# A two-layer transformer kernel: weights' low parts in four GpSimd subtractions, with a reordered start, layer change, bridge and Sinkhorn tail

### Which function is being tuned?

```python
x = x + _L0_xattn_ref(_layernorm(x, axis=-1), ctx_4096, L0_xattn_Wq, L0_xattn_bq, ...)
x = x + _L0_ffn_ref(_layernorm(x, axis=-1), ...)
x = x + _L1_xattn_ref(_layernorm(x, axis=-1), ctx_4096, ctx_4096, pos_BxS2, mask_BxSxS2_ik0, ...)
x = x + _L1_ffn_ref(_layernorm(x, axis=-1), ...)

# attention of layer 1
q = q * cos + _rotate_half(q) * sin
k = k * cos + _rotate_half(k) * sin
scores = jnp.einsum('bhqd,bhkd->bhqk', q, k) / jnp.sqrt(jnp.float32(D))
attn = jax.nn.softmax(jnp.where(mask == 0, -1e9, scores), axis=-1)
x = jnp.einsum('bhqk,bhkd->bhqd', attn, v) ... @ Wo

# feed-forward part of layer 1
x_norm = x * jax.lax.rsqrt(jnp.mean(x * x, axis=-1, keepdims=True) + RMS_EPS)
Z = ((x_norm @ W_res.T).reshape(B, T, n, n) + H_res_base) / tau
for _ in range(50):
    u = -jax.nn.logsumexp(Z + v[..., None, :], axis=-1)
    v = -jax.nn.logsumexp(Z + u[..., :, None], axis=-2)
H_res = exp(Z + u[..., :, None] + v[..., None, :])
```

### Which lines change?

- GpSimd's subtraction for the query and output weights is done by four instructions of 128x512 in place of one of 128x2048.
- The start of layer 0: the tokens are loaded ahead of the weights and the context, their normalization and transposes are done ahead of the key and value products, the value product's last pass stands behind the first query product, and the rotary tables are gathered and turned later and in parts (cosines in step 0, sines in step 1, written by ScalarE).
- The change of layers: two rotary products (places 0 and 1) are started inside the last normalization; in step 0 VectorE takes the sine products of places 1 and 4 straight from PSUM, and GpSimd subtracts them; the query weights of step 0 are split by columns in four parts; in step 1 the value product goes ahead of the scores, in a bank of its own.
- Layer 1's last steps: PE transposes `x` itself in place of `x` minus its mean, and the mean's share is taken from the logits by column sums of the mixing weights; the output weights' split of the bridge is done at the place of the other steps, and the one of step 14 ahead of the query weights' split; the loops of two over steps 11 to 14 are written out.
- The Sinkhorn rounds of the last four tiles: a renewal's logarithm, exponential and sums are made beside two more rounds on the old matrix, and the switch to the new one is one product on the factors.

```diff
             def split_lo(raw, hi, lo, hi_done, sets, done):
                 pool.wait_ge(hi_done, sets)
-                pool.tensor_tensor(lo[:], raw[:], hi[:], ALU.subtract).then_inc(done, 1)
+                if hi is wq_hi or hi is wo_hi:
+                    for c in range(KC - 1):
+                        pool.tensor_tensor(lo[:, c, :], raw[:, c, :], hi[:, c, :], ALU.subtract)
+                    pool.tensor_tensor(lo[:, KC - 1, :], raw[:, KC - 1, :], hi[:, KC - 1, :], ALU.subtract).then_inc(done, 1)
+                else:
+                    pool.tensor_tensor(lo[:], raw[:], hi[:], ALU.subtract).then_inc(done, 1)
...
+            for t in range(HT):
+                sp.dma_start(x[:, t, :], x_of[:, t, :]).then_inc(x_in[t], 16)
             load_w(*qkv_loads(0)[1], 0, None)
             for c in range(KC):
                 sp.dma_start(rot[:, c, :], ctx_of[:, c, half(0)]).then_inc(ctx_in[c], 16)
             load_w(*qkv_loads(0)[2], 0, None)
-            for t in range(HT):
-                sp.dma_start(x[:, t, :], x_of[:, t, :]).then_inc(x_in[t], 16)
             load_w(*qkv_loads(0)[0], 0, None)
...
+                norm_turn(0, (0, 1))
+                hi_hi(key_bank, wk_hi, wk_hi_done)
+                norm_turn(0, (2, 3))
+                hi_hi(values_bank, wv_hi, wv_hi_done)
+                hi_lo(key_bank, wk_hi)
+                lo_hi(key_bank, wk_lo, wk_lo_done, a["qk_ready"])
+                hi_lo(values_bank, wv_hi)
                 pe.wait_ge(z_split, HT)
...
+                    if i == 0:
+                        lo_hi(values_bank, wv_lo, wv_lo_done, a["vt_ready"])
...
                 for t in range(HT):
+                    if t == 1 and between is not None:
+                        between()
                     dve.tensor_scalar(z_nat_of[m][:, t, :], x[:, HT * (m % 2) + t, :], mean_var[:, t, 0:1], rstd[:, t:t + 1],
                                       ALU.subtract, ALU.mult).then_inc(z_nat_ready, 1)
...
-                norm_finish(4 + h)
-
+                norm_finish(4 + h, (lambda: turn_qk(att[1], 0, 1, 0, 0, (0, 1))) if h else None)
...
+                    if n in sines:
+                        dve.tensor_tensor(rot[0:64, 2 + b, :], src[64:128, :], sin[64:128, half(h)], ALU.mult)
+                        dve.tensor_tensor(rot[64:128, 2 + b, :], src[0:64, :], sin[0:64, half(h)], ALU.mult)
                     dve.tensor_tensor(rot[:, b, :], src, cos[:, half(h)], ALU.mult).then_inc(a["qk_read"], 1)
...
+                    minus = n in sines
+                    if not minus:
+                        pool.wait_ge(a["qk_swapped"], swaps_done(idx, n))
+                        pool.tensor_tensor(rot[:, 2 + b, :], rot[:, 2 + b, :], sin[:, half(h)], ALU.mult).then_inc(a["qk_sin"], 1)
+                        pool.wait_ge(a["qk_sin"], swaps_done(idx, n))
...
+                if layer_of(a) and not last:
+                    turn_add(a, s * 5 + 5, 1 - h, st.h_next, qk_order(first, 1), DVE_SINES if first else ())
+                last_weights = layer_of(a) and isinstance(s, int) and s == 14
+                if last_weights:
                     split_lo(wo_raw, wo_hi, wo_lo, wo_hi_done, st.o + 1, wo_lo_done)
-                if layer_of(a) and not last:
-                    turn_add(a, s * 5 + 5, 1 - h, st.h_next, qk_order(first, 1))
...
-                pe.wait_ge(zc_ready, n + 1)
+                pe.wait_ge(att[1]["o_added"], (4 * BRIDGE - HT if n < HT else 8 * GROUPS - 2 * HT) + n + 1)
+                if n == 0:
+                    pe.wait_ge(consts_made, 5)
                 for c in range(KC):
-                    mm = pe.transpose(zc_bank[n][:, tok(c)], zc_nat(n)[:, tok(c)], ident[:])
+                    mm = pe.transpose(zc_bank[n][:, tok(c)], x[:, STREAM_TILES[n], tok(c)], ident[:])
...
             for h in range(2):
+                if h:
+                    refresh(0)
                 act.wait_ge(y_ready, h + 1)
...
-            refresh(0)
...
             for c in range(REFRESHES):
-                done += ROUNDS_LEVELS
-                level(sink_from_act, c * 2 + 3, sink_order, lambda t: dve.tensor_tensor(lse[:, :, t], lse[:, :, t], fac[:, :, t], ALU.add))
-                level(sink_order, done + 1, sink_order, lambda t: dve.tensor_tensor(T[:, t], Z[:, t], over_cols(lse[:, 0, t]), ALU.add))
-                level(sink_order, done + 2, sink_to_act, lambda t: dve.tensor_tensor(T[:, t], T[:, t], over_rows(lse[:, 1, t]), ALU.add))
-                level(sink_from_act, c * 2 + 4, sink_order, lambda t: dve.memset(fac[:, 1, t], 1.0))
-                done += 3
-                iterations(done, ROUNDS, ROUND)
-            done += ROUNDS_LEVELS
-            for i in range(LAST_ROUND):
-                iteration(done)
-                done += 6
+                iteration(done, c, gives=spare)
+                iteration(done + 6, c, took=spare, beside=beside_first(c))
+                iteration(done + 12, c, beside=beside_second(c))
+                done += 6 * (SWITCH + 1)
+                level(sink_order, done, sink_order, lambda t: dve.tensor_tensor(
+                    fac[:, 1, t], fac[:, 1, t], lse[:, 1, t.start - HT:t.stop - HT], ALU.mult))
+                done += 1
+                dve.wait_ge(sink_from_act, 6 + 2 * c)
+                if c == 0:
+                    iteration(done, 1)
+                    iterations(done + 6, 2, 6, 1)
+                    done += 6 * (ROUND - SWITCH - 1)
+            iterations(done, 2, LAST_ROUND // 2, 2)
+            done += 6 * LAST_ROUND
```

More of the change, by code:

```diff
@@ L231, in bank, with value_bank @@
             return ring[:, FIVE_BANKS[j % 5] if banks == FIVE else (15 * banks + j) % RING, :]
+        def value_bank(layer, s, banks):
+            return ring[:, 3, :] if layer and isinstance(s, int) and s == 1 else bank(banks, 0)
         def last_bank(i):
@@ L255, in qk_order, with swaps_done @@
             return (GH,) + tuple(range(GH)) if layer else tuple(range(GH))
+        def swaps_done(idx, n):
+            if isinstance(idx, int) and idx < 10:
+                return idx + n + 1 - (sum(place < n for place in DVE_SINES) if idx else 0)
+            return idx + (n + 1 - len(DVE_SINES))
         def qk_done(a):
@@ L598, in make_scores @@
                         mm.then_inc(a["scores_ready"], 1)
-                if not first:
+                values_first = layer_of(a) and isinstance(s, int) and s == 1
+                if layer_of(a) and isinstance(s, int) and s == 2:
+                    pe.wait_ge(mix_in, 16)
+                    pe.wait_ge(consts_made, 3)
+                    for c in range(KC):
+                        mm = pe.matmul(sums_bank, ones, mix_w[:, c, :], start=(c == 0), stop=(c == KC - 1))
+                    mm.then_inc(consts_made, 1)
+                if values_first:
+                    pe.wait_ge(a["qk_read"], s * 5 + 4)
+                elif not first:
                     make_scores()
@@ L667, in step @@
                         project_out(a, bank(r, 7 + i), i)
-                if not last:
-                    pe.wait_ge(a["qk_read"], s * 5 + (8 if first and layer_of(a) else 10))
                 if tables_too:
-                    turn_tables(0)
-                    turn_tables(1)
+                    pe.wait_ge(a["qk_read"], 9)
+                    turn_tables(0, 0)
+                elif not last:
+                    pe.wait_ge(a["qk_read"], s * 5 + (8 if first else 9 if bridge else 10))
+                sines_too = not layer_of(a) and isinstance(s, int) and s == 1
+                if sines_too:
+                    pe.wait_ge(a["o_added"], 3)
+                    turn_tables(1, 0)
                 pe.wait_ge(a["v_split"], s + 1)
@@ L784, in attention @@
                     step(a, step_of_layer1(10))
-                    with pe.Fori(0, 2) as i:
-                        step(a, step_of_layer1(i * 2 + 11, 11))
-                        step(a, step_of_layer1(i * 2 + 12, 12))
+                    for s in (11, 12, 13, 14):
+                        step(a, step_of_layer1(s))
                     step(a, step_of_layer1(15), last=True)
@@ L1065, in step @@
                 early_wo = not first and (last_group or layer_of(a))
-                if st.fresh and not last and early_wo and not bridge:
+                if st.fresh and not last and early_wo:
                     act.wait_ge(a["op_ready"], s * 4)
                     split_hi(wo_raw, wo_hi, wo_in, st.o + 1 + layer_of(a), wo_hi_done)
[L1069 to L1073, removed]
+                if sines_too:
+                    sines_out(0)
+                if not (first and layer_of(a)):
+                    outputs_hi()
+                if tables_too:
+                    cosines_out(1)
+                if sines_too:
+                    sines_out(1)
                 if st.fresh and not last and not early_wo:
@@ L1132, in attention @@
                 step(a, step_of_layer1(10), quiet=0)
-                with act.Fori(0, 2) as i:
```

(46 more changed lines are left out.)

289 lines of the change are left out of this document (179 added, 110 removed).

### Where does the old version spend its time?

One profiled execution on the slowest core, in us unless ns is written; L12 is line 12 of the kernel. 1 busy time (PEld: TensorE's weight loads), 2 busy tenths in 40 slices (PEclk: granted clock), 3 DMA queues, 4 the chain that ended last, 5 costly groups with the idle time before them and its releaser, 6 DMA issues.

```text
span 1213.8 us, 20093 instructions
## 1 busy us (share of the span) xinstructions
PE 1141.2 (94%) x7060; PEld 897.2 (74%) x7060; DVE 771.6 (64%) x2079; ACT 540.2 (45%) x916; POOL 598.6 (49%) x378
## 2 busy tenths in 40 slices
PE   6999999999999999999989999999999999998762
PEld 4788888888888888777768888888877888876520
DVE  6554545454545454676766555555577888889898
ACT  5533333333333233322554454555545565543772
POOL 4532222131404141440697888888857788882002
PEclk9999999999999999999989999999999999998886
DMA  9120202020202020010212222222212222200001
GB/s 293 37 88 1 88 0 86 0 86 0 78 9 78 9 78 1 18 53 1 89 52 88 84 74 74 76 84 87 85 46 87 88 88 87 71 0 1 1 18 52
DMA packets 59115, 70.94 MB, mean 58 GB/s; under 512 B 7088, under 2 KB 31280, under 8 KB 59056
## 3 DMA queue, kind: packets, MB, share of 16 engines
q1 hardware_dynamic: 58096, 69.11, 18.0%
q0 software_dynamic: 384, 1.05, 0.4%
q10 hardware_dynamic: 576, 0.02, 0.0%
HBM read 68.07 MB, written 2.10 MB: 58 GB/s over the span
## 4 chain that ended last, share of the span: by engine, by line
PE 71%; POOL 11%; DVE 8%; issue 6%; ACT 3%; DMA 1%; POOLq 0%; SPq 0%; DVEq 0%
PE ring L507 20%; PE ring L509 20%; PE ring L508 20%; PE scores L596 4%; POOL rot L1289 4%; PE ring L687 3%; POOL wq_lo L1265 2%; POOL wo_lo L1265 2%; POOL q L1292 2%; DVE red L2027 1%; DVE fac L2028 1%; DVE sink_t L2025 1%; PE ring L612 1%; PE ring L891 1%; DMA wv_raw<-in_wkv 1%
## 5 line engine op out<-in xcount | busy, mean ns | idle before, releaser
L507 PE MATMUL ring<-z_hi,wq_hi 128*128 128x512 f32 x512 | 201.3, 393 | 1.9 <-DVE z_lo L1512 1.9
L507 PE MATMUL ring<-wo_hi,o_hi 128*128 128x512 f32 x496 | 197.4, 398 | 4.5 <-POOL wo_lo L1265 2.5
L509 PE MATMUL ring<-z_hi,wq_lo 128*128 128x512 f32 x512 | 200.4, 391 | 0.0
L508 PE MATMUL ring<-z_lo,wq_hi 128*128 128x512 f32 x512 | 200.3, 391 | 0.0
L509 PE MATMUL ring<-wo_hi,o_lo 128*128 128x512 f32 x496 | 194.1, 391 | 0.0
L508 PE MATMUL ring<-wo_lo,o_hi 128*128 128x512 f32 x496 | 193.7, 390 | 0.0
L1530 DVE TENSOR_TENSOR x<-ring,x 128x512 f32<-128x512 f32 x120 | 82.4, 688 | 134.9 <-PE ring L509 133.1
L1307 POOL TENSOR_TENSOR probs<-probs,row_inv_sb 128x512 f32<-128x512 f32 x64 | 66.0, 1053 | 198.6 <-DVE row_inv_sb L1705 198.6
L1265 POOL TENSOR_TENSOR wq_lo<-wq_raw,wq_hi 128x2048 fp32r<-128x2048 f32 x23 | 106.0, 4610 | 75.7 <-ACT wq_hi L949 75.7
L1265 POOL TENSOR_TENSOR wo_lo<-wo_raw,wo_hi 128x2048 fp32r<-128x2048 f32 x22 | 101.6, 4618 | 77.2 <-ACT wo_hi L949 77.2
L1073 ACT ACTIVATE o_hi<-ring 128x512 fp32r<-128x512 f32 x128 | 65.8, 599 | 140.4 <-PE ring L687 138.5
(11 more groups left out here) (318 smaller groups left out, 2251.5 us busy)
## 6 DMA issues: line engine op xcount, KB each, us to landing
wq_raw<-in_wq SPq DMA_DIRECT2D x23, 1024.0 KB, 5.7
wo_raw<-in_wo SPq DMA_DIRECT2D x22, 1024.0 KB, 5.4
wk_raw<-in_wk SPq DMA_DIRECT2D x15, 256.0 KB, 5.2
wv_raw<-in_wv SPq DMA_DIRECT2D x15, 256.0 KB, 4.3
wk_raw<-in_wkv SPq DMA_DIRECT2D x8, 256.0 KB, 5.7
wv_raw<-in_wkv SPq DMA_DIRECT2D x8, 256.0 KB, 2.8
out_x<-x SPq DMA_DIRECT2D x8, 256.0 KB, 2.0
rot<-in_ctx_t SPq DMA_DIRECT2D x4, 256.0 KB, 6.7
```

The costliest lines, as they stand in the source:

```text
L507: pe.matmul(dst, hi_a[c], hi_b[c], start=(c == 0), stop=False)
L508: pe.matmul(dst, hi_a[c], lo_b[c], start=False, stop=False)
L509: last = pe.matmul(dst, lo_a[c], hi_b[c], start=False, stop=stop and c == n - 1)
```

### How long did it take before?

| what | value |
|---|---|
| time, median of 3 | 1213.37 us |
| the profiled execution's own time | 1215.57 us |
| its span in the trace | 1213.8 us |
| PE busy | 1141.2 us, 94% |
| DVE busy | 771.6 us, 64% |
| ACT busy | 540.2 us, 45% |
| POOL busy | 598.6 us, 49% |
| granted TensorE clock, mean | 0.972 of full |

### What was expected?

TensorE was taken to bound both layers' attention steps and VectorE the Sinkhorn tail, with time lost at seams. Gains of 26 us less 2 us for GpSimd's subtractions gave about 1189 us, range 1177 to 1202 us.

### Did it help?

The edit saved 1.0% of the run time.

The changed kernel took 1201.07 us, the median of 4 runs (1199.99 to 1203.4), against 1213.66 us for the kernel before, the median of 4 (1211.72 to 1216.28): a ratio of 0.9897 with a 95% interval of 0.9872 to 0.9922, 12.6 us faster. The profiled executions are 1215.57 us before and 1199.99 us after, the second the shortest of its four, so that the two traces (spans 1213.8 and 1198.2 us) lie 15.6 us apart and show 3 us more than the medians do.

A forecast was written before the change was run, and what follows sets the result against it.

The forecast's parts named there:

- the term for the last attention step: Before the last attention step, where TensorE waits and slows for the output weights: 3 us gain.
- the tail: Sinkhorn tail: renewals made beside the rounds and logits no longer waiting for centred tokens, 9 us gain.
- the start: Start of the kernel: tokens first, against TensorE's wait for normalized tokens and its lowered clock, 4 us gain.
- That the steady steps are bound by TensorE: Attention steps of both layers: TensorE is busy nearly without a gap, and the other engines' work lies beside it.
- GpSimd's added time lies beside it: Four subtractions cost 0.6 us more per split, 26 us of GpSimd in all, nearly all beside TensorE; 2 us allowed.
- The change of layers: Change of layers: two products started inside the last normalization, two sine products off GpSimd; 7 us gain with the clock.
- The bridge: The bridge, step 9 of layer 1: an estimated 3 us gain.
- The strongest way to the other side: Layer 1: GpSimd becomes the bound, 15 steps lengthen, half the seam gains are lost: 1228 us; chance of slower 0.05.

### Why was the prediction right on the side and too large in the sum?

The forecast was 1189 us, 24 us faster, in a range of 1177 to 1202; measured were 1201.07 us, 12.6 faster. The side and the main places were right. The size was half of the forecast's: the term for the last attention step went the other way, a part of the tail's did not come, and the start's came on one of its two grounds alone.

**The main cause of the gain.** Two things, both outside the steady attention steps, which take 31.45 us before and after. First, VectorE no longer stops for ScalarE in the Sinkhorn rounds of the last tiles: the 50 rounds take 73.96 us in place of 80.54, and with the old renewals put back alone the kernel took 1207.00 us, 5.9 us more. Second, the seams ahead of the last attention step (step 15 of layer 1), which are the start, the end of layer 0, the change of layers and the bridge (step 9 of layer 1), are 10.9 us shorter in the profiled pair. Of these, 3.6 us are idle time of TensorE that is gone (25.6 to 22.0 us), and 7.3 us are busy time that shrank though 8 products were added. The time at half clock up to there (a granted clock of 0.5, 1.2 GHz in place of 2.4) fell from 17.1 to 3.4 us; 1.4 us of it had passed while TensorE waited anyway, and the other 12.2 are worth an estimated 6.1 us at half the speed. At the start 11 products ahead of the first clock record are spaced 0.43 us in the kernel before and none after, an estimated 2.2 us more, and the 8 added products take 0.9 us back. So in this pair the seams gave twice as much through the clock as through the waits. The last attention step then gave 1.8 us back.

The pair flatters the change: its traces lie 15.6 us apart, the medians 12.6. Averaged over the three traces of the old order (two of the kernel before, one of it with the four subtractions) and the four or five in which a seam has the new one, the start to step 2 gains 1.7 us (2.8 in the pair), step 15 of layer 0 with the first feed-forward part 0.9 (-0.3), the change of layers 4.3 (4.9) and the bridge with the step behind it 2.1 (3.5): 9.0 us in place of 10.9.

**That the steady steps are bound by TensorE, and GpSimd's added time lies beside it: right.** The four subtractions of 128x512 in place of one of 128x2048 made GpSimd 25 us busier, and the steps stayed at 31.45 us. With one subtraction again the kernel took 1199.82 us, with ranges that overlap the changed kernel's. The forecast allowed them 2 us; the traces show 1.1 us of idle time at the seams and 0.65 us in the last step. Their price for one split was also sized too high: the four pieces take 5.05 us from first start to last end (3.80 and 1.25 in the chain of waits) against 4.61 us, 0.44 and not 0.6 us, since they start 1.26 us apart though each is recorded with 1.30. In the kernel before, the four subtractions alone made it 1.2 us faster (0.9987, 0.9975 to 0.9998), with more idle time in five places and a bridge of 40.07 us at full clock in place of 43.15 with 5.2 us at half. There TensorE's wait for the centred tokens was 0.6 us in place of the 2.0 of both traces of the kernel before, so the subtractions' timing has a part in it; but one of these two traces (43.15 and 42.28 us) has no half clock behind that wait either. How much of the 3 us is the timing and how much chance stays open.

**The step that failed: 3 us off the last step's wait for the output weights.** The forecast took the move of the output weights' split ahead of the query weights' as a gain, from a stretch in which TensorE waits 1.9 us for it. It cost time: the changed kernel needs 35.38 us from the start of step 15 of layer 1 to the end of the last projection, the kernel before 33.55. ScalarE makes the high part of the output weights only 1.5 us ahead of that step's scores, in either kernel, because it waits for the projection that still reads the old one. So GpSimd stood idle 4.28 us with the query weights' high part at hand, and made their low part later, in front of the softmax scaling, which started 12.6 us behind the step's start in place of 10.5. TensorE waits 0.7 us for the output weights and then 3.0 us for the values. With the old order put back alone the kernel took 1198.62 us, 2.4 us less (with intervals against the kernel before that overlap), and the section 34.07 us, so 1.3 of the 1.8 us are the move. The rest is the finer split: with one subtraction again and the new order the section took 34.73 us, 0.65 less. The forecast had looked at the wait it shortened and not at what the moved work waits for, nor at what is now behind it. Against the forecast this term is off by 4.8 us, the largest miss.

**The tail: 9 us forecast, 6.6 us measured.** The stops of VectorE were read as 4.8 and 1.6 us, 6.4 in sum, and that came. The 2.6 us more, for logits that no longer wait for centred tokens, did not: from the last projection's end to the first round it is 9.30 us in both. In the kernel before TensorE's own queue filled that time; ahead of the last transposes stand 24 small products:

```profile
1111.76 2.76 PE L830 MATMUL ring<-mix_w,q 128*128 128x24 f32 x24
1114.42 0.66 PE L821 MATMUL scores<-ident,wo_raw 128*128 128x128 f32 x4
```

The transposes follow them without a gap, so the centring had been done beside them, and taking it away moved no end. The centring did hold TensorE up at another place, the bridge (below).

**The change of layers: 7 us forecast, 4.9 us measured.** The mechanism was right: TensorE's idle time in its first two steps fell from 5.40 to 1.53 us and the 6.8 us at half clock are gone. With the two sine products put back alone these two steps took 2.3 us more and 3.4 us of half clock came back. The forecast counted a gain ahead of the first scores of layer 1 as well, from VectorE's 3.37 us of normalization that no longer stand before the rotary chain. They are off the chain, but TensorE had waited only 1.1 us for these scores and waits 1.0 us now. From step 15 of layer 0 to these scores it took 99.91 us in place of 99.59: the changed kernel's trace has 3.4 us at half clock in the first feed-forward part, and the kernel before's has none. Between traces that are alike in this, the section is 0.7 us shorter (100.64 to 99.91, with the half clock) or 0.9 (99.59 to 98.70, without).

**The start: 4 us forecast, 2.8 us measured.** The forecast gave two grounds, TensorE's wait for the normalized tokens and the lowered clock behind it. TensorE did not wait less: with the tokens first its first product starts at 10.5 us in place of 5.9, and its idle time up to step 0 rose from 10.33 to 12.46 us. The clock's part came: its busy time fell from 26.69 to 22.40 us for as good as the same products (104 and 105), none of them spaced as at half clock. The first section is 2.2 us shorter and step 0 another 3.1, and 2.5 come back in steps 1 and 2, where the rotary tables and their waits went. The forecast left out this last term. The gain is also unsure from one execution to the next: the start took 34.86, 35.16, 35.30, 37.41 and 37.69 us in five traces (the changed kernel and four variants with the same start), with 12.4 to 12.8 us of idle time in each, and 36.68 to 37.45 in three with the old. What differs is how many of the 72 products of the first weights are spaced 0.43 us in place of 0.23: none in three of the five, 5 and 7 in the two others, and 18, 13 and 18 in the old order. By the Trainium skill (TensorE: Matmul & The Clock Gate, Part 1) the same kernel has different numbers of cold products at its start from run to run; these traces agree, with none, 5 and 7 for the same order of work.

**The bridge: 3 us forecast, 3.5 us measured,** nearly all of it clock: 0.5 us less idle time, and 6.8 us at half clock gone. The forecast gave no working for its 3 us, so that it came near is luck. TensorE's wait of 2.0 us for the centred tokens is gone, since it transposes `x` itself, and a wait of 1.6 us for the keys has come (first the kernel before, then the changed one; us in total, times, longest):

```profile
PE ring L821 <- DVE cos L1495: 2.0, 1, 2.0
```

```profile
PE scores L615 <- POOL k L1384: 1.6, 1, 1.6
```

The bridge and the step behind it took 71.84 to 71.92 us, at full clock, in all five traces of the new order, and 75.35, 74.36 and 72.29 us in the three of the old, the last of them (with the four subtractions) at full clock too. At like clock the new order is only 0.4 us ahead there, and no run undid the change at the bridge alone.

**The strongest way to the other side, GpSimd as the bound of layer 1's steps (1228 us): not seen.** The steps stayed at 31.45 us, and over the whole kernel GpSimd still stood idle 67.5 us ahead of the output weights' splits, waiting for ScalarE.

### What carries over to other kernels?

Where an engine is the bound but for short holes, count for each hole its clock too: here 3.6 us less idle time came with 10.9 us less time in the profiled pair (9.0 on average over the traces), because slow stretches behind the holes went as well. One pair of traces can't price this; take several of each kernel. Before moving work ahead in a queue, look up when its own input arrives: a split moved ahead of another stood waiting 4.28 us for its high part and pushed the other one into the softmax's way. And a stage taken off a chain gives nothing where another engine's queue covers it, as the 24 small products covered the centring, and only 1.1 us where TensorE waits no longer than that, as at the first scores of layer 1.

### What did the runs show of the hardware?

The half clock behaves like a price on idle time, with some chance in it. In the eight traces of this case the old change of layers (5.4 us of idle time) was followed by 6.8 us at half clock in each of three, the version with 2.5 us by 3.4 us in its one trace, and the new one (0.4 us) by none in four. Step 1 of layer 1, with 5.4 and 3.3 us at half clock in the two traces of the kernel before, took 33.97 and 33.01 us where a steady step takes 31.45: 2.5 and 1.6 us, about half of the slow time. The Trainium skill (TensorE: Matmul & The Clock Gate, Terms) puts the penalty at the throttled time times one less the clock's share, which is half of it; these traces agree, with 2.5 and 1.6 us where that gives 2.7 and 1.7.

Small waits may or may not bring a slow stretch. In the first feed-forward part TensorE waits 2.0 us at the same place in all eight traces; 3.4 us at half clock follow in six of them and not in two. At the bridge of the kernel before a wait of 2.0 us is followed by half clock in one trace and not in the other, and a wait of 1.2 us in both: the bridge took 43.15 and 42.28 us. GpSimd's pieces of 128x512 overlap by 0.04 us when they follow each other, so that busy time sums (25 us more) overstate what the finer split costs (0.44 us for each of 44 splits, 19 us).
